# Transposes of two earlier windows issued ahead of the scores in a windowed-attention layer

## The edit

The calls to `post_A1` and `post_X` move from behind the scores to the head of the loop turn, in front of the x transposes, the projections and the scores. Their instructions and operands stay as they are. `post_XR` and `post_A2` stay where they were.

```diff
             if gi - 1 >= 0 and gi - 1 < NW and PHASE >= 4:
+                post_A1(gi - 1)
                 pre_B(gi - 1)
             if gi - 2 >= 0 and PHASE >= 4:
+                post_X(gi - 2)
                 pre_C2(gi - 2)
...
-            if gi - 1 >= 0 and gi - 1 < NW and PHASE >= 4:
-                post_A1(gi - 1)
             if gi - 2 >= 0 and PHASE >= 4:
-                post_X(gi - 2)
                 post_XR(gi - 2)
             if gi - 1 >= 0 and gi - 1 < NW and PHASE >= 4:
                 post_A2(gi - 1)
```

## The computation

```python
def attn(x):                       # 16 heads of 64, windows of 128 tokens
    q, k, v = x @ Wq + bq, x @ Wk + bk, x @ Wv + bv
    # each window of queries sees its own and the previous window of keys
    dots = einsum('bwie,bwje->bwij', bq, look_around(bk)) * d ** -0.5
    attn = softmax(where(causal_mask | pad_mask, -max, dots))
    return einsum('bwij,bwje->bwie', attn, look_around(bv)) @ Wo + bo

def ffn(x):
    return einsum('bsd,od->bso', x, W) + b + (x @ V_r) @ C.T   # rank 32

x = layernorm(x + attn(x))
x = layernorm(x + ffn(x))
```

## Baseline

| what | value |
|---|---|
| time, median of 3 runs | 2648.41 us |
| time of the profiled execution | 2647.77 us |
| its span (slowest core) | 2646.2 us |
| PE busy | 1877.3 us, 71% |
| ScalarE busy | 1048.6 us, 40% |
| VectorE busy | 632.1 us, 24% |
| GpSimd busy | 420.5 us, 16% |
| mean granted TensorE clock, slowest core | 0.811 |
| chain that ended last, by engine | PE 60%, ACT 14%, DVE 13%, issue 6% |

### One profiled run, no edit

One profiled execution on the slowest core, in us unless ns is written; L12 is line 12 of the kernel. 1 busy time (PEld: TensorE's weight loads), 2 busy tenths in 40 slices (PEclk: granted clock), 3 DMA queues, 4 the chain that ended last, 5 costly groups with the idle time before them and its releaser, 6 DMA issues.

```text
span 2646.2 us, 37891 instructions; the slowest of 8 cores (2638.8 to 2646.2 us)
## 1 busy us (share of the span) xinstructions
PE 1877.3 (71%) x13245; PEld 988.1 (37%) x13436; DVE 632.1 (24%) x1646; ACT 1048.6 (40%) x1701; POOL 420.5 (16%) x297
## 2 busy tenths in 40 slices
PE   0166867868686786868677686867868686786865
PEld 0133433434343343434333343433434343343432
DVE  1112132131312213131322313132131312213132
ACT  2224343443434344343433434343443434344343
POOL 0012112021211202121120202112021211202111
PEclk9997877878787787978778787877878787887877
DMA  6520101001010100101010010101001010100000
GB/s 185 136 64 9 40 17 49 9 17 41 25 40 17 48 9 17 41 25 40 17 49 9 17 40 25 41 17 48 9 17 41 25 41 17 48 9 17 9 17 32
DMA packets 29376, 90.81 MB, mean 34 GB/s; under 512 B 7682, under 2 KB 7682, under 8 KB 29188
## 3 DMA queue, kind: packets, MB, share of 16 engines
q1 hardware_dynamic: 19972, 54.81, 6.8%
q0 software_dynamic: 9216, 33.56, 3.1%
HBM read 54.81 MB, written 33.55 MB: 33 GB/s over the span
## 4 chain that ended last, share of the span: by engine, by line
PE 60%; ACT 14%; DVE 13%; issue 6%; DMA 4%; DVEq 1%; ACTq 1%; SPq 0%; POOL 0%; POOLq 0%
PE p L654 18%; PE p L393 12%; PE p L486 9%; PE p L675 8%; ACT ep L738 6%; DVE y L452 3%; ACT aofm L542 3%; PE u L821 3%; ACT outb L579 2%; PE u L376 2%; DVE ep L758 2%; DVE y L512 2%; PE u L777 2%; PE u L407 2%; DVE xfm L641 2%
## 5 line engine op out<-in xcount | busy, mean ns | idle before, releaser
L542 ACT ACTIVATE aofm<-y 128x1024 bf16<-128x1024 f32 x128 | 135.3, 1057 | 655.0 <-DVE y L452 505.2
L717 PE MATMUL ps<-qfm,kfm 64*128 64x128 bf16 x1792 | 171.8, 252 | 273.7 <-ACT ep L738 270.1
L524 POOL DMA_DIRECT2D out<-outb x64 | 36.8, 575 | 1958.7 <-ACT outb L579 1587.2
L393 PE MATMUL p<-wo,aofm 128*128 128x512 bf16 x960 | 327.7, 516 | 21.9 <-DVE ep L758 13.6
L738 ACT ACTIVATE ep<-ps 128x512 bf16<-128x512 f32 x496 | 296.3, 597 | 79.3 <-PE ps L717 4.3
L654 PE MATMUL p<-xfm,wq 128*128 128x512 bf16 x992 | 252.0, 415 | 85.4 <-DVE xfm L641 81.2
L382 DVE COPY aofm<-u 128x1024 bf16<-128x1024 bf16 x64 | 44.3, 692 | 1025.0 <-PE u L376 1024.8
L486 PE MATMUL p<-wt,x2fm 128*128 128x512 bf16 x961 | 272.8, 447 | 8.5 <-issue 6.8
L717 PEld LDWEIGHTS ps<-qfm,kfm 64*128 64x128 bf16 x1792 | 106.6, 107 | 336.7 <-issue 336.5
L654 PE MATMUL p<-xfm,wk 128*128 128x512 bf16 x1008 | 222.8, 379 | 0.8
L675 PE MATMUL p<-wv,xfm 128*128 128x512 bf16 x1008 | 222.8, 379 | 0.8
(11 more groups left out here) (84 smaller groups left out, 1908.1 us busy)
## 6 DMA issues: line engine op xcount, KB each, us to landing
x_sb<-x SPq DMA_DIRECT2D x16, 2048.0 KB, 9.0
out<-outb POOLq DMA_DIRECT2D x64, 512.0 KB, 2.9
y<-Wq SPq DMA_DIRECT2D x8, 512.0 KB, 4.4
y<-Wk SPq DMA_DIRECT2D x8, 512.0 KB, 4.3
y<-Wv SPq DMA_DIRECT2D x8, 512.0 KB, 4.3
y<-Wo SPq DMA_DIRECT2D x8, 512.0 KB, 4.4
y<-Wf SPq DMA_DIRECT2D x8, 512.0 KB, 4.4
y<-Vr SPq DMA_DIRECT2D x8, 16.0 KB, 1.9
```

Source lines behind the costliest of these rows:

```text
L393: fns = [(lambda e, ci=ci, b=bank, h=half: e.matmul(b[:], aofm[:, ci, :], wo[:, ci, h * 512:(h + 1) * 512], start=(ci == 0), stop=(ci == N ...
L542: tok = kb.emit("ac", lambda e: e.activation(aofm[:].rearrange("p c f -> p (c f)"), ybuf[:], AF.Square, accum_out=cols[:, C_VAR:C_VAR + 1] ...
L717: e.matmul(b[:, r:r + 128], ks, qs, start=True, stop=True))
```

## On the chip

The kernel now needs 6.4% less time.

| | before | after |
|---|---|---|
| time, median | 2647.55 us | 2478.94 us |
| ratio, 95% interval | | 0.9363 [0.9353, 0.9373] |
| profiled execution, span of the slowest core | 2646.2 us | 2477.5 us |
| mean granted TensorE clock, all cores | 0.811 to 0.813 | 0.850 to 0.851 |

The kernel became 168.6 us (6.4%) faster. Rows of the page after: busy times, and the two groups of matmuls that stand at either end of the second half of a turn.

A forecast was written before the change was run, and what follows sets the result against it. TensorE was taken to wait for ScalarE's layernorm, then be paced by exponentials, then run a serial piece. Gains of 132 and 10 us gave 2506 us; 20 us clock loss made it 2525 us, range 2470 to 2590.

The forecast's parts named there:

- The main cause: Between last scores and output projection, turns without projections: output projection starts 2.75 us earlier, 48 x 2.75 = 132 us.
- the clock: Output projection, started sooner after the idle stretch, may run more at half speed: 0.4 us per turn, 20 us lost.
- The transposes cost nothing at the head: Head of turns without projections: some 2.1 us of transposes fit into TensorE's 5.02 us wait for ScalarE at no cost.
- Turns with projections: 16 turns: two copies delay projections by 1.7 us, shorter piece behind scores wins perhaps 2.3 us; 10 us gained in all.
- The sum of the order of the work: Whole loop, before any clock loss: 132 us without projections and 10 us with them, 142 us, giving 2506 us.
- the other way: TensorE's idle stretch: a shorter one may equally keep the granted clock up; no size or chance given.
- The feared effect: Output projection started sooner after idling: wholly at clock 0.5 it would take 6.0 us, 1.5 us more.

## Afterwards

### Why the prediction was right, and which term of it was not

The time, 2478.94 us, lies in the range of 2470 to 2590 us, 9 us from its lower end; the gain was 168.6 us where 122 us were forecast. The main cause is the one forecast, and its size is nearly exact; the clock had the wrong sign.

- **The main cause: the serial stretch behind the scores, 48 x 2.73 us.** The prediction said that two sets of transposes, a wait for VectorE's copy and the rank-32 product stand on the path between the last scores and the output projection, and that 2.75 us of this goes. Measured, the stretch went from 3.83 to 1.10 us, 2.73 us, averaged over 45 turns (1.09 to 1.11 us in each of them after). It follows the order of the work in every run: with the attention transposes alone moved it was 2.97 us, with the feed-forward transposes alone 1.88 us, with the transposes doubled at the head and nothing moved 3.84 us, and that kernel took 2649.66 us, as long as before. Part of the agreement to 0.02 us is luck: the turn that was read lacks the record of the first matmul of the output projection, which made the stretch look 0.39 us longer (4.29 us from the first transposes, 3.90 us on a core with all records) and put a wait of 0.33 us behind the rank-32 product that was not there; subtracted, the two nearly cancel. And some of the 2.73 us is clock: with TensorE kept near full speed the same change took 2.42 us off the stretch.
- **The transposes cost nothing at the head.** Right: TensorE waited there 5.02 us for ScalarE's second layernorm, and still waits 4.1 to 4.4 us. The kernel with the transposes added there had a ratio of 1.001 [0.9997, 1.0022].
- **Turns with projections: 1.7 us lost in front, 2.3 us won behind.** Measured 1.59 and 2.18 us, net 0.59 us. The loss comes from the two copies ahead of the x copies on VectorE: with the x copies put first, the projections started 1.73 us earlier again.
- **The sum of the order of the work** was forecast as 142 us; by these numbers it is 48 x 2.73 + 16 x 0.59 = 140 us. The 48 and 16 count the first turns as whole ones, though some pieces are missing there; over the 59 complete turns that were added up it is 45 x 2.73 + 14 x 0.59 = 131 us.
- **The clock, the term that failed.** The prediction took 0.4 us per turn, 20 us in all, as lost: "started earlier, sooner after the idle stretch, more of it may run at half speed". Measured, the pieces outside the stretch and the start of the projections became shorter, by 0.41 us in turns without projections and 1.05 us in those with: 48 x 0.41 + 16 x 1.05 = 37 us won, or 33 us over the 59 turns. With the 131 us from the order that makes up, but for rounding, the 165 us by which these 59 turns became shorter. The prediction had also named the other way, that a shorter idle stretch may keep the clock up, and gave it no price; transposes put into that wait with nothing else moved did not change the time, so that alone was not the way either. The feared effect was there, but elsewhere: the feed-forward matmuls lost 0.68 us per turn, while the output projection won 0.62 us, the pieces up to the feed-forward 0.35 us and the way to the last scores 0.12 us. What the forecast missed is that the old clock was worse than one turn showed: turns of about 25.2 and 29.3 us alternated for the most part, the long ones with slower output projections (5.87 us against 5.14 us) and feed-forward matmuls (5.47 us against 3.62 us), and the one turn that was read for the sum, 25.2 us, was one of the short ones. After, almost every turn takes 23.8 to 24.0 us. Against the turn that was read the clock took back about 1.4 us, more than the 0.4 us forecast; the long turns, which were not looked at, made it a gain.
- **This term does not belong to the change as such.** Per turn without projections, the pieces outside the stretch took 23.19 us before, 22.78 us with the change, 22.25 us with the attention transposes alone moved, 22.19 us with the feed-forward transposes alone, 23.58 us with the change and the x copies first. That is why the halves gained 74 and 177 us and the whole only 169 us: not the stretch, which adds up (0.86 + 1.95 = 2.81 against 2.73 us), but the clock does not add up. With TensorE kept at work by added matmuls, clock 0.97 and 0.95, the change was worth 82.6 us: 129 us from the order, 53 us of it taken back by feed-forward matmuls at half speed and the piece ahead of them. With the same order of work in both, the added matmuls alone took the kernel before from 2647.55 to 2458.82 us, so half speed had cost it at least that difference, 189 us.

What stays open: why the granted clock falls at one place of the turn and not at another was not isolated. The runs show only that it differs between kernels with the same matmuls, and that the pieces outside the stretch changed by up to 1.4 us per turn without projections.

### What to carry to other kernels

Look for short dependent work behind the last result of a paced stage (transposes, a copy, a wait for it) whose operands were ready long before, and issue it ahead of a wait that the engine has anyway: as far as the order of the work goes, the gain is what the stretch loses times the turns, and here the forecast from one turn came within 0.02 us of the mean. Look at the in-order engine that serves the moved work too: VectorE's two copies cost 1.6 us in front of each projection stage. Price the clock apart and over many turns, not one; where it wanders between levels it gave or took tens of microseconds for an edit here, so two edits must be timed together before their gains are added, and half of a change can be as fast as the whole (2471.12 us with the feed-forward transposes alone moved).

### What the runs showed of the hardware

- Putting about 1 us of transposes into the 5.0 us wait hardly changed the clock (0.811 to 0.813 before, 0.813 to 0.817 with them) and did not change the time (ratio 1.001); filling nearly all of TensorE's waits lifted it to 0.97 and took 189 us off the kernel before, though it added 1,670 matmuls of 128x512 per core. The two differ in the amount and in the kind of the added work; which of these decides was not separated.
- The granted clock of a turn depends on more than the instructions of that turn: the same sixteen 128x512 matmuls took 3.62 us or 5.47 us in successive turns of one kernel, and the whole turn 25.2 or 29.3 us. Starting the projections 1.7 us earlier in every fourth turn made the other three 0.81 us longer each, with the same instructions.
